# Attention over two batches at a time, with the probability transposes between 512-column matmuls

## The diff under test

The attention stage takes two batches (512 tokens) at a time, in eight steps of one pair of heads; a "unit" is one batch of the pair. q and k of a step fill one bank each and are written by 512-column matmuls, so are the v of 128 tokens (all columns of eight heads) and the output product. The transposes of the first unit's probabilities are issued between the six matmuls of q and k, those of the second between the three of the output; the others follow behind. v is computed two units ahead. ScalarE no longer makes a full copy of z (`z_full`); the low part of z is subtracted on VectorE straight from PSUM, and no longer on GpSimd. `zh` and `zl` are rings of two. `q_copy` and `k_copy` take the place of two copies with q and k of one pair each. Preparation and routing handle four tiles at a time, in other steps than before.

```diff
-NS = NPAIR // 2
+NS = NPAIR
+UNITS = 2 * NS
...
-            def z_low(b, s):
-                pool.wait_ge(z_ready, step_of(b, s) + 1)
...
-            def z_full(b, s):
-                nc.scalar.activation(zf[s % 2][:], Z[:], ACT.Copy).then_inc(z_ready, 1)
...
+            def z_low(b, s):
+                k = step_of(b, s)
+                dve.wait_ge(z_hi, k + 1)
+                nc.vector.tensor_tensor(zl[s % 2][:], Z[:], zh[s % 2][:].bitcast(F32), ALU.subtract).then_inc(z_lo, 1)
...
+            def pe_transpose_prob(b, u, n):
+
+                g, h, j, c = at(b, u), n // 4, n // 2 % 2, n % 2
+                if n == 0:
+                    pe.wait_ge(prob_ready, g + 1)
+                if n % 4 == 0 and not (isinstance(b, int) and g < 1):
+                    pe.wait_ge([pT_even, pT_odd][h], g)
+                ins = nc.tensor.transpose(
+                    PT[h][:, j * SEQ + c * P:j * SEQ + (c + 1) * P],
+                    prob[u % 4][:, h, c, j * P:(j + 1) * P], ident[:])
+                if n % 4 == 3:
+                    ins.then_inc(pT_ps, 1)
+
+            def pe_qk_and_transposes(b, s, par, after, tb, u):
...
+                for k, (o, hi, lo, done) in enumerate(((QPS, wqh, wql, q_ps), (KPS, wkh, wkl, k_ps))):
+                    if after is not None:
+                        pe.wait_ge(exp_done, after + k)
+                    for n, (w, y) in enumerate(((hi, yTh), (lo, yTh), (hi, yTl))):
+                        ins = nc.tensor.matmul(o[:], w[:, pair], y[par][:], start=n == 0, stop=n == 2)
+                        if n == 2:
+                            ins.then_inc(done, 1)
+                        if tb is not None:
+                            pe_transpose_prob(tb, u, 3 * k + n)
+                if tb is not None:
+                    pe_transpose_prob(tb, u, 6)
+                    pe_transpose_prob(tb, u, 7)
...
+            def pe_o_and_transposes(b, s, tb, u):
+
+                pe.wait_ge(z_lo, step_of(b, s) + 1)
...
+                for n, (w, z) in enumerate(((woh, zh), (wol, zh), (woh, zl))):
+                    ins = nc.tensor.matmul(PJ[:], w[:, s, :], z[s % 2][:], start=s == 0 and n == 0,
+                                           stop=s == NS - 1 and n == 2)
+                    if n == 2:
+                        ins.then_inc(o_part, 1)
+                    if tb is not None:
+                        pe_transpose_prob(tb, u, n)
+                if tb is not None:
+                    for n in range(3, 8):
+                        pe_transpose_prob(tb, u, n)
...
                     if valid(nb):
-                        pe.wait_ge(exp_done, 2 * g + 1)
-                        pe_qk(nb, 2 * ns, par if ns else 1 - par)
-                        pe.wait_ge(exp_done, 2 * g + 2)
-                        pe_qk(nb, 2 * ns + 1, par if ns else 1 - par)
-                    if valid(tb):
-                        pe_transpose_probs(tb, 2 * ts)
+                        pe_qk_and_transposes(nb, ns, par if ns else 1 - par, 2 * g + 1, tb if valid(tb) else None, 2 * ts)
...
+                    if valid(vb):
+                        pe.wait_ge(exp_done, 2 * g + 3)
+                        pe_v(vu, par if s + 2 < NS else 1 - par)
...
                     if valid(ob):
-                        pe_o(ob, os_)
-                    if valid(tb):
-                        pe_transpose_probs(tb, 2 * ts + 1)
+                        pe_o_and_transposes(ob, os_, tb if valid(tb) else None, 2 * ts + 1)
```

More of the change, by code:

```diff
@@ L25 @@
 NG = NT // GT
-BT = SEQ // P
+NSB = NB // 2
+TOK = 2 * SEQ
+BT = TOK // P
 EPS = 1e-5
@@ L139, in macaron_kernel, with tokens @@
         c_vare, c_rs, c_mul, c_add = [sb(f"c_{k}", [P, BT]) for k in ("vare", "rs", "mul", "add")]
[L141 to L153, removed]
+        def tokens(q, k):
+            return shared[q][:, k * TOK:(k + 1) * TOK].rearrange("p (t d) -> p t d", d=D)
+        x1 = [tokens(2, i) for i in range(2)]
+        x1y = [tokens(2, 2 + i) for i in range(2)]
+        ya, x2, oT = tokens(3, 0), tokens(3, 1), tokens(3, 2)
+        yTh = [sb(f"yTh{i}", [P, TOK], F32R) for i in range(2)]
+        yTl = [sb(f"yTl{i}", [P, TOK], F32R) for i in range(2)]
+        qT, kT = sb("qT", [P, TOK]), sb("kT", [P, TOK])
+        V = [X[:, 8 * t:8 * t + 8, :].rearrange("p c d -> p (c d)") for t in range(2)] + \
+            [wqk[:, t * NH * DK:(t + 1) * NH * DK] for t in range(2)]
         nbias = [sb(f"nbias{i}", [P, 4]) for i in range(4)]
@@ L160, in macaron_kernel @@
                   for h in range(2)] for i in range(2)]
-        zh = sb("zh", [P, NPAIR, SEQ], F32R)
-        zl = sb("zl", [P, NPAIR, SEQ], F32R)
-        zf = [sb(f"zf{i}", [P, 2 * SEQ]) for i in range(2)]
+        zh = [sb(f"zh{i}", [P, TOK], F32R) for i in range(2)]
+        zl = [sb(f"zl{i}", [P, TOK], F32R) for i in range(2)]
         SC = [[ctx.enter_context(nc.psum_tensor(f"SC{i}{h}", [P, 512], F32)) for h in range(2)] for i in range(2)]
@@ L478, in macaron_kernel, with at @@
         ot = out.rearrange("b (t p) d -> p (b t) d", p=P)
-        QKPS = SC[0]
+        QPS, KPS = SC[0]
         VPS = SC[1][0]
         MB = SC[1][1]
[L489 to L493, removed]
+        LOGITS = MB[:, 0:BT * NE].rearrange("p (n e) -> p n e", e=NE)
+        RANKS = MB[:, 0:(BT + 1) * NE].rearrange("p (n e) -> p n e", e=NE)
         def valid(b):
-            return not isinstance(b, int) or 0 <= b < NB
-        def at(b, p):
-            return b * NPAIR + p
+            return not isinstance(b, int) or 0 <= b < NSB
+        def at(b, u):
+            return b * UNITS + u
         def run(eng, batch):
@@ L505, in run @@
             batch(1, 1)
-            with eng.Fori(1, NB // 2 - 1) as k:
+            with eng.Fori(1, NSB // 2 - 1) as k:
                 batch(2 * k, 0)
                 batch(2 * k + 1, 1)
[L509 to L512, removed]
+            batch(NSB - 2, 0)
+            batch(NSB - 1, 1)
+            batch(NSB, 0)
+            batch(NSB + 1, 1)
         def seq(b):
@@ L530, in is_step0, with early, v_unit @@
             return isinstance(b, int) and b == 0 and s == 0
+        def early(b, s):
+            return isinstance(b, int) and step_of(b, s) < 2
+        def v_unit(b, s):
+            return (b, s + 2) if s + 2 < NS else (b + 1, s + 2 - NS)
         @block.sync
@@ L695, in _ @@
                     route_exp(0, g - 1)
-                residual(0, g, X[:, g * GT:(g + 1) * GT, :])
+                residual(0, g, X[:, g * GT:(g + 1) * GT, :], range(GT))
             route_exp(0, NG - 1)
@@ L711, in prep_hi, with q_copy, exps @@
                 act.wait_ge(yT_ps, b + 1)
[L712 to L721, removed]
+                nc.scalar.activation(yTh[par][:], MB[:], ACT.Copy).then_inc(yT_hi, 1)
+            def q_copy(b, s):
+                k = step_of(b, s)
+                act.wait_ge(q_ps, k + 1)
+                if not is_step0(b, s):
+                    act.wait_ge(scores_ps, 4 * k)
+                nc.scalar.activation(qT[:], QPS[:], ACT.Copy).then_inc(q_ready, 1)
+            def exps(b, u, h):
+                g = at(b, u)
                 act.wait_ge(bias_ready, 2 * g + h + 1)
@@ L743, in z_high, with v_copy, x_plus_y @@
                 act.wait_ge(z_ps, k + 1)
[L744 to L748, removed]
-            def z_full(b, s):
-                nc.scalar.activation(zf[s % 2][:], Z[:], ACT.Copy).then_inc(z_ready, 1)
-            def x_plus_y(b, par):
+                if not early(b, s):
+                    act.wait_ge(o_part, k - 1)
+                nc.scalar.activation(zh[s % 2][:], Z[:], ACT.Copy).then_inc(z_hi, 1)
+            def v_copy(b, u):
+                act.wait_ge(v_ps, step_of(b, u) + 1)
+                half = slice((u // BT) * TOK, (u // BT + 1) * TOK)
+                nc.scalar.activation(V[u % BT][:, half], VPS[:], ACT.Copy).then_inc(v_ready, 1)
+            def x_plus_y(b, par, tiles):
                 if not is_first(b, 2):
@@ L756, in x_plus_y @@
                 act.wait_ge(c_aff, 2 * b + 2)
-                for j in range(BT):
+                for j in tiles:
                     ins = nc.scalar.activation(x1y[par][:, j, :], x1[par][:, j, :], ACT.Identity,
                                                bias=c_add[:, j:j + 1], scale=c_mul[:, j:j + 1])
-                ins.then_inc(x_plus_ya, 1)
+                if tiles[-1] == BT - 1:
+                    ins.then_inc(x_plus_ya, 1)
             def batch(b, par):
@@ L766, in batch @@
                     zb, zs = steps_back(b, s, 2)
+                    vb, vu = v_unit(b, s)
                     if valid(b):
@@ L779, in batch @@
[L779 to L785, removed]
+                    if valid(vb):
+                        v_copy(vb, vu)
@@ L794, in batch @@
-                    if s == 1 and valid(b - 2):
-                        residual(1, b - 2, x2)
+                        nc.scalar.activation(oT.rearrange("p t d -> p (t d)"), PJ[:], ACT.Copy).then_inc(oT_ready, 1)
                     if valid(tb):
```

(130 more changed lines are left out.)

179 lines of the change are left out of this document (83 added, 96 removed).

## The program it belongs to

```python
x = x + 0.5 * _L0_ffn_ref(_layernorm(x), ...)
x = x + _L0_attn_ref(_layernorm(x), w_q, w_k, w_v, w_o)
x = x + 0.5 * _L0_ffn_ref(_layernorm(x), ...)

def _L0_attn_ref(x, w_q, w_k, w_v, w_o):          # x (16, 256, 128), 16 heads of 64
    q = einsum('bsd,hdk->bhsk', x, w_q); k = ...; v = ...
    weights = softmax(einsum('bhqk,bhmk->bhqm', q, k) / 8)
    z = einsum('bhqm,bhmk->bhqk', weights, v)
    z = transpose(z, (0, 2, 1, 3)).reshape(b, s, h * dk)
    return x + einsum('bse,ed->bsd', z, w_o)
```

## Baseline

| what | value |
|---|---|
| median of 3 runs | 793.31 us (792.83 to 795.45) |
| profiled execution | 793.51 us, span 791.4 us |
| PE / PEld busy | 705.6 us (89%) / 579.5 us (73%) |
| ACT busy | 531.8 us (67%) |
| DVE busy | 501.7 us (63%) |
| POOL busy | 459.8 us (58%) |

### Profiler output for the unedited kernel

One profiled execution on the slowest core, in us unless ns is written; L12 is line 12 of the kernel. 1 busy time (PEld: TensorE's weight loads), 2 busy tenths in 40 slices (PEclk: granted clock), 3 DMA queues, 4 the chain that ended last, 5 costly groups with the idle time before them and its releaser, 6 DMA issues. The chain is left out here.

```text
span 791.4 us, 18074 instructions
## 1 busy us (share of the span) xinstructions
PE 705.6 (89%) x5674; PEld 579.5 (73%) x5674; DVE 501.7 (63%) x1512; ACT 531.8 (67%) x1630; POOL 459.8 (58%) x333
## 2 busy tenths in 40 slices
PE   6963988999999999999999999999999999996594
PEld 3832956887878787877777787878787878785294
DVE  7761526556685857676767667676767676765252
ACT  3750317878878787777868686969687878782131
POOL 4774534665574747474756575757565665744243
PEclk9575999999999999999999999999999999999897
DMA  8962520000000000000000000000000000000220
GB/s 242 334 192 60 152 73 8 2 7 9 8 22 9 20 7 20 7 20 7 24 0 23 0 18 3 13 4 13 4 13 2 13 4 8 3 9 8 63 82 24
DMA packets 37880, 30.27 MB, mean 38 GB/s; under 512 B 4394, under 2 KB 34813, under 8 KB 37840
## 3 DMA queue, kind: packets, MB, share of 16 engines
q1 hardware_dynamic: 32448, 23.14, 10.0%
q0 software_dynamic: 4096, 5.94, 2.2%
q10 hardware_dynamic: 1296, 0.69, 0.3%
HBM read 15.40 MB, written 18.97 MB: 43 GB/s over the span
## 5 line engine op out<-in xcount | busy, mean ns | idle before, releaser
L620 POOL TENSOR_TENSOR shared<-shared,rsum 128x1024 f32<-128x1024 f32 x128 | 239.6, 1892 | 178.4 <-DVE rsum L903 178.4
L728 ACT ACTIVATE shared<-SC,nbias 128x256 f32<-128x256 f32 x512 | 234.6, 481 | 115.6 <-DVE nbias L894 115.6
L894 DVE TENSOR_REDUCE nbias<-SC 128x2 f32<-128x512 f32 x256 | 160.3, 683 | 23.3 <-PE SC L1067 20.6
L1108 PE MATMUL Z<-X 128*64 128x256 f32 x1024 | 125.1, 386 | 22.0 <-DVE X L910 10.8
L1082 PE MATMUL PT<-ident,shared 128*128 128x128 f32 x1024 | 136.0, 275 | 5.4 <-ACT X L738 5.3
L1067 PE MATMUL SC<-QK 64*128 64x256 f32 x1024 | 127.9, 389 | 2.1 <-DVE QK L889 1.8
L1082 PEld LDWEIGHTS PT<-ident,shared 128*128 128x128 f32 x1024 | 114.7, 141 | 11.6 <-issue 9.0
L1108 PEld LDWEIGHTS Z<-X 128*64 128x64 f32 x1024 | 70.1, 137 | 69.4 <-issue 42.6
L910 DVE COPY X<-PT 128x512 f32<-128x512 f32 x128 | 87.9, 687 | 50.3 <-PE PT L1082 50.2
L1067 PEld LDWEIGHTS SC<-QK 64*128 64x128 f32 x1024 | 94.1, 186 | 21.3 <-issue 12.1
L728 ACT ACTIVATION_READ_ACCUMULATOR shared<-SC,nbias 128x1 f32 x512 | 109.2, 213 | 0.0
(11 more groups left out here) (155 smaller groups left out, 1502.3 us busy)
## 6 DMA issues: line engine op xcount, KB each, us to landing
disp<-empty SPq DMA_DIRECT2D x8, 516.0 KB, 6.2
wqk<-disp SPq DMA_DIRECT2D x12, 258.0 KB, 2.9
X<-in_x_dram SPq DMA_DIRECT2D x4, 512.0 KB, 6.8
ewo<-in_wo_dram SPq DMA_DIRECT2D x8, 256.0 KB, 6.8
x_dram<-shared SPq DMA_DIRECT2D x4, 512.0 KB, 7.7
X<-in_wi_dram SPq DMA_DIRECT2D x8, 256.0 KB, 6.0
shared<-x_dram SPq DMA_DIRECT2D x16, 128.0 KB, 2.0
out_dram<-r_row SPq DMA_DIRECT2D x16, 128.0 KB, 1.8
```

What stands on the lines that cost most here:

```text
L620: nc.gpsimd.tensor_tensor(v, v, bc(rsum[q][:], SEQ), ALU.mult).then_inc(prob_ready, 1)
L728: ins = nc.scalar.activation(prob[p % 4][:, h, c, :], SC[p % 2][h][:, c * SEQ:(c + 1) * SEQ], ACT.Exp, bias=nbias[p % 4][:, k:k + 1], accu ...
L894: nc.vector.tensor_reduce(nbias[p % 4][:, 2 * h:2 * h + 2], SC[p % 2][h][:].rearrange("p (c k) -> p c k", c=2), AX.X, ALU.max, negate=True ...
L1108: ins = nc.tensor.matmul(Z[DK * h:DK * h + DK, i * SEQ:(i + 1) * SEQ], V[:, j, (2 * p + h) * DK:(2 * p + h + 1) * DK], probT[i][h][:, j, : ...
```

## Timing with the edit

Faster: a run takes 3.3% less time than it did.

| | before | after |
|---|---|---|
| median, us | 794.03 (792.83 to 795.45, 4 runs) | 766.56 (765.58 to 771.63, 4 runs) |
| ratio of the times | | 0.9666, 95% interval 0.962 to 0.9713 |
| profiled execution, us (span) | 793.51 (791.4) | 767.05 (765.3) |
| span until the first scores, us | 119.0 | 123.7 |
| start of the first scores to start of the last (64 steps), us | 585.8 | 558.4 |

The change makes the kernel 3.3% faster, 27 us, and all of it lies between the first and the last scores: 27.4 us. What the start lost (4.7 us) the end gave back in part (3.4 us).

A forecast was written before the change was run, and what follows sets the result against it. The prediction took TensorE, 95% busy, to bound the attention stage, with a second bound, a loop of 8.2 us, close below. It summed 793 - 49 (64 steps, 0.77 us each) + 4 (filling and draining) = 748 us, range 728 to 780.

The forecast's parts named there:

- capped them at 49 us: Attention stage: not all of TensorE's gain usable, so 8.75 us per step, 64 times 0.77 us is 49 us off.
- 512 columns: 2.65 us instead of 2.95 us per step: TensorE, q and k matmuls among others: twelve 512-column matmuls replace twenty-four of 256, halving starts; 2.65 instead of 2.95 us.
- Nine transposes hide their weights, 0.04 us off each: TensorE, attention step: nine of sixteen transposes load weights under a long matmul ahead; 0.04 us off each, 0.35 us.
- Routing and preparation half as often: 0.2 us of waits per step: Attention stage: routing and preparation come half as often at twice the width, put at 0.2 us of waits.
- A loop of 8.2 us just below: Attention step, scores through exponential and transpose copy to second eight transposes: a second bound of 8.2 us limits TensorE's gain.
- Filling and draining cost 4 us: Pipeline start and end: filling and draining with two batches instead of one costs some 4 us.

## Review

### Why the prediction was right in direction and too large in size

The forecast was 748 us with a range of 728 to 780 us; the kernel took 766.56 us. The direction and the range held. The expected gain of 45 us was 27 us, and the two largest terms of the sum that gave it were wrong: wide matmuls and hidden weight loads stood for 42 of the 54 us that it took off before it capped them at 49 us, and they brought about 4 us. That the time lies in the range all the same is in part luck: most of what they lacked came from waits that the forecast did not look at.

**The main cause.** The gain is a wait that went away, and it hung on where two small pieces of the routing stood in the instruction order. In the kernel before, ScalarE's exponential of the routing came late in the last step of a batch; VectorE waited for it ahead of the softmax's reciprocals, GpSimd's normalisations began late, they held VectorE's two-input product (`route_final`) for 1.89 us, and the copy that the product with v needs stood behind that product. TensorE idled 1.0 to 1.5 us at the head of a batch, thirteen times, and 0.3 to 0.5 us more behind it, 22.7 us in all. The change moves both pieces away. With nothing but that one exponential issued a step earlier, the kernel before takes 768.0 us, 0.9652 of its time; the whole change measures 0.9666. With both pieces put back, the changed kernel takes 787.81 us, so 21 of its 27 us are gone: 14.0 us of them between the first and the last scores, 5.7 us behind the last, where the same wait comes once more, and 1.6 us at the start, where the changed kernel with the transposes in blocks is 1.9 us longer too.

**"512 columns: 2.65 us instead of 2.95 us per step", 19 us in all.** Mis-sized. The forecast divided 1.53 us by twelve matmuls and got 0.127 us (24 of which would be 3.05 us; how 2.95 us came about it does not say). But the first of the twelve carries the start of the group, 0.22 us to the second; the others follow each other at 0.12 us, and a 512-column matmul takes 0.23 us. With each 512-column matmul as two of 256 the changed kernel takes 770.71 us: the width is worth about 4 us.

**"Nine transposes hide their weights, 0.04 us off each", 22 us in all.** This step failed. A transpose costs 0.11 us between long matmuls as in a block. Its own load does go under the long matmul, but the load of the next matmul's weights then starts only with the transpose, and a load that no long stream covers costs 0.11 us: eight matmuls of 8 columns with a load each take 1.03 us, as eight transposes do. So in either order one load for each transpose stays uncovered; that is read from the rows, and no run changed the loads alone. What is shown is the sum: with the transposes in blocks the changed kernel takes 766.94 us, so the interleaving is worth nothing. The Trainium skill, "TensorE: Matmul & The Clock Gate", section "Back-to-back issue gap", says that the spacing in a stream of load and matmul pairs is set by both; the trace agrees, with the same 1.03 us for eight pairs of 8 columns and for eight of 128.

**"Routing and preparation half as often: 0.2 us of waits per step", 13 us in all.** Right in kind, and about right for what it names. With the exponential and the routing's end put back, the changed kernel still has the waits, but once for two batches: some 11 us instead of 22.7 us. What the step lacks is the order: the change also moved the two pieces, so all 22.7 us went, 0.35 us per step. One batch at a time with the exponential earlier has none of these waits either, so coming half as often was not needed for it.

**"A loop of 8.2 us just below."** It set nothing: TensorE was busy for the whole of the window from 300 to 400 us, and steps without other work took 8.57 us.

**"Filling and draining cost 4 us."** The start took 4.7 us more, the end 3.4 us less. Not foreseen was a stall where the loop of the changed kernel returns, once: two steps take 11.43 and 10.22 us there instead of 9.03 and 8.57 us, 4 us in all.

So from the first scores to the last the change took 27.4 us off, and moving the one exponential in the kernel before 26.2 us (559.6 instead of 585.8 us). Beside that, two batches at a time and all of the matmul work add 1.2 us, or 5 us without the stall. Taken the other way round, the changed kernel with the two pieces put back gains 13.4 us there, as it has half as many of the waits, and moving them gains the other 14.0 us: the two ways to the same waits do not add up.

### What to carry to other kernels

Before matmuls are reshaped on an engine that shows 95% busy, look for where the missing 5% sits: here it stood at one place per batch, and following it back over three engines led to one instruction whose place cost 26 us. A VectorE or ScalarE instruction of 0.2 us can cost microseconds when it stands ahead of a copy that TensorE needs, so sort each engine's order by who waits for the result, and look at how long the small operations on SBUF take while GpSimd is at work: a product of two SBUF tensors took 1.89 us here and a TENSOR_SCALAR 3.17 us, where they take 0.165 and 0.156 us alone. Do not count on long matmuls to hide the loads of short ones between them: 128-column transposes between 512-column matmuls saved nothing over blocks here.

### What the runs showed of the hardware

A held VectorE instruction does not get its turn when one GpSimd instruction ends and the next is ready. With the routing's end alone moved into the next batch, an instruction of two elements per partition began at 419.69, as the second of two normalisations did (the two take 3.75 us from 417.84), and was held for 3.17 us: over the end of that normalisation at 421.59 and through the subtraction behind it, which ends at 422.82.

Where its loop returns, the changed kernel has a pause in which TensorE waits for nothing that the profile shows, and behind it the granted clock is lower. Windows of the kernel after:

```profile
403.30:405.60 2.30, 0.00 (x0) 0.00 (x0) 0.69 (x1) 0.94 (x3) 0.00 (x0) 1.00 0.11 35
405.60:409.00 3.40, 3.39 (x16) 2.38 (x16) 1.29 (x2) 0.81 (x3) 0.00 (x0) 0.55 0.53 145
409.00:415.80 6.80, 6.80 (x46) 4.93 (x44) 4.25 (x13) 5.38 (x19) 4.11 (x3) 0.97 0.01 4
```

After 2.3 us of idle TensorE the granted clock is 0.55, close to the lower of its two levels (1.2 of 2.4 GHz), for the next 3.4 us, and the sixteen score records take 3.47 us instead of 2.00 us. Three variants of the changed kernel show the same pause with 2.69 to 3.84 us. The kernel before, whose loop has half the steps to a turn and returns five times, shows none of over 0.3 us; with the change's parts on the other engines alone, that loop shows a wait of TensorE of 0.50 to 0.84 us at each return. The Trainium skill, "Runtime: NRT & Kernel Launch", section "Instruction fetch mechanics", says that a taken branch to a page that is not held forces a fetch before execution goes on. Whether that is the cause here was not tried.
